# Routing sums moved behind the logits, and the experts' second choice written to the output, in a graph and expert layer

### Which function is being tuned?

```python
x = x + gnn(xn, ...) + mix(xn, ...)               # x1 below
xn = layernorm(x) * gamma + beta
logits = xn @ Wr + br                             # 8 experts
top_vals, top_idx = top_k(logits, 2)
w = softmax(top_vals)
for e in range(8):
    h = gelu(xn @ W1[e] + b1[e])                  # 256 -> 512
    y = y + (h @ W2[e] + b2[e]) * w_full[..., e]  # 512 -> 256
return x + y
```

### Which lines change?

In the routing stage, the identity matmuls of pair i+1 are issued behind the logits of pair i-1, instead of those of pair i ahead of them. In the expert stage, the second choice's blocks gather the x1 rows into SBUF, add them to the weighted output on VectorE, and store the sum to the output's rows by indirect DMA; the copy of x1 at the end is removed.

```diff
                 if not below(i, 2):
                     rank(i - 2, (u - 2) % DEPTH)
-                sum_rest(i, u)
                 if not below(i, 1):
                     logits(i - 1, (u - 1) % DEPTH)
-
+                if not (isinstance(i, int) and i == PAIRS - 1):
+                    sum_rest(i + 1, (u + 1) % DEPTH)
+
+            sum_rest(0, 0)
             over_fours(pe, body)
...
-            whole = N // 16 * 16
-            lines = 16 * (whole // 16 // 11)
-            sp.dma_start(out[0:lines * 11, :].rearrange("(a b) d -> a (b d)", b=11),
-                         scratch["x1"][0:lines * 11, :].rearrange("(a b) d -> a (b d)", b=11)).then_inc(s_out, 16)
-            sp.dma_start(out[lines * 11:N, :], scratch["x1"][lines * 11:N, :]).then_inc(s_out, 16)
-            sp.wait_ge(s_out, 32)
...
                 for c in range(2):
-                    nc.vector.tensor_scalar(y[:, s, c, :], y[:, s, c, :], share[:, s, c:c + 1], None,
-                                            ALU.mult).then_inc(s_y, 1)
+                    if m == 0:
+                        nc.vector.tensor_scalar(y[:, s, c, :], y[:, s, c, :], share[:, s, c:c + 1], None,
+                                                ALU.mult).then_inc(s_y, 1)
+                    else:
+                        dve.wait_ge(s_old[s][c], 16 * (k - BLOCKS // 2) + 16)
+                        nc.vector.scalar_tensor_tensor(out=y[:, s, c, :], in0=y[:, s, c, :], scalar=share[:, s, c:c + 1],
+                                                       in1=before_y[:, s, c, :], op0=ALU.mult, op1=ALU.add).then_inc(s_y, 1)
...
+            def gather(k, s):
+                q = 2 * k + s
+                if isinstance(k, int) and k == BLOCKS // 2 and s == 0:
+                    for ss in range(2):
+                        for c in range(2):
+                            pool.wait_ge(s_add[ss][c], 16 * (BLOCKS // 2))
+                            pool.nop(nofuse=True)
+                pool.wait_ge(s_share, q + 1)
+                pool.nop(nofuse=True)
+                for c in range(2):
+                    pool.indirect_dma_start(before_y[:, s, c, :], None, scratch["x1"][:, :],
+                                            bass.IndirectOffsetOnAxis(ap=node[:, s, c:c + 1], axis=0)
+                                            ).then_inc(s_old[s][c], 16)
+
             def body(k, s, m):
                 q = 2 * k + s
+                if m == 1:
+                    gather(k, s)
                 for c in range(2):
                     pool.wait_ge(s_y, 2 * q + c + 1)
                     pool.nop(nofuse=True)
...
-                    pool.indirect_dma_start(scratch["x1"][:, :],
-                                            bass.IndirectOffsetOnAxis(ap=node[:, s, c:c + 1], axis=0),
-                                            y[:, s, c, :], None, compute_op=ALU.add).then_inc(s_add[s][c], 16)
+                    at = bass.IndirectOffsetOnAxis(ap=node[:, s, c:c + 1], axis=0)
+                    if m == 0:
+                        pool.indirect_dma_start(scratch["x1"][:, :], at, y[:, s, c, :], None,
+                                                compute_op=ALU.add).then_inc(s_add[s][c], 16)
+                    else:
+                        pool.indirect_dma_start(out[:, :], at, y[:, s, c, :], None, bounds_check=N - 1,
+                                                oob_is_err=False).then_inc(s_add[s][c], 16)
```

More of the change, by code:

```diff
@@ L1707, in expert_phase @@
         y = sb("x_y", [P, 2, 2, D])
+        before_y = sb("x_before", [P, 2, 2, D])
         gamma = sb("x_gamma", [P, HALF])
@@ L1725, in expert_phase @@
         s_add = [[sem(f"x_added{s}{c}") for c in range(2)] for s in range(2)]
-        s_out = sem("x_out_stored")
+        s_old = [[sem(f"x_before{s}{c}") for c in range(2)] for s in range(2)]
         block = ctx.enter_context(nc.Block())
```

### What did one profiled run look like?

The page is one execution under the profiler, slowest core; times in us unless marked ns, Lnnn a source line. Parts: engine busy times, 40 slices in busy tenths (PEclk is TensorE's granted clock), DMA queues, the critical chain, the costliest instruction groups (busy, mean ns, idle before and its releaser), DMA issues. The chain is left out here.

```text
span 4947.6 us, 83828 instructions
## 1 busy us (share of the span) xinstructions
PE 3722.4 (75%) x16502; PEld 2928.5 (59%) x16634; DVE 2244.0 (45%) x10240; ACT 1246.0 (25%) x2628; POOL 3233.9 (65%) x2248
## 2 busy tenths in 40 slices
PE   4776777777777778788887788876366639999995
PEld 3565555555555556666666666654233328888885
DVE  4445444444444445555555555554366632222221
ACT  0222222222222222222222222222011114444442
POOL 1335888888888888888888888888344424444442
PEclk8998888888888888888888888887555559999998
DMA  6995777777777777777777777776866646666666
GB/s 193 344 335 90 99 97 96 98 97 96 100 96 96 99 97 104 109 104 105 106 105 109 108 104 105 106 96 79 234 215 215 212 132 140 143 144 145 144 142 181
DMA packets 631665, 670.39 MB, mean 135 GB/s; under 512 B 64743, under 2 KB 586179, under 8 KB 631361
## 3 DMA queue, kind: packets, MB, share of 16 engines
q0 software_dynamic: 293040, 312.13, 47.1%
q1 hardware_dynamic: 324992, 348.48, 23.1%
q10 hardware_dynamic: 13584, 9.24, 0.7%
HBM read 268.15 MB, written 414.27 MB: 138 GB/s over the span
## 5 line engine op out<-in xcount | busy, mean ns | idle before, releaser
L825 POOL DMA_INDIRECT agg<-msg,sidx x1664 | 2575.1, 1548 | 543.0 <-issue 383.7
L1027 PE MATMUL bank<-rows,Cmat 128*128 (+1 forms) x3328 | 1026.2, 449 | 126.5 <-issue 85.6
L1179 ACT COPY msg<-bank 128x512 f32<-128x512 f32 x832 | 486.9, 585 | 2240.2 <-DMA agg<-msg,sidx 1959.6
L1027 PEld LDWEIGHTS bank<-rows,Cmat 128*128 128x128 f32 x3328 | 689.6, 223 | 339.0 <-issue 248.4
L893 DVE SCALAR_TENSOR_TENSOR sidx<-seen_sum,trash,srcf 128x4 int32<-128x4 f32 x416 | 92.8, 223 | 1453.5 <-DMA agg<-msg,sidx 1453.2
L1888 POOL DMA_INDIRECT x_rows_and_trash<-x_y,x_node x224 | 345.1, 1541 | 544.0 <-DVE x_y L1872 494.2
L1012 PE MATMUL bank<-Emat,pick 128*128 128x128 f32 x3328 | 529.9, 311 | 143.1 <-DVE seen L880 94.6
L876 DVE TENSOR_SCALAR Emat<-bank,srcf,wtf 128x128 f32<-128x128 f32 x1664 | 565.1, 400 | 0.0
L1012 PEld LDWEIGHTS bank<-Emat,pick 128*128 128x128 f32 x3328 | 510.4, 225 | 47.9 <-issue 17.3
L880 DVE SCALAR_TENSOR_TENSOR seen<-bank,srcf,prior 128x128 f32<-128x128 f32 x1664 | 479.8, 342 | 0.0
L1387 POOL DMA_INDIRECT expert_table<-r_z,r_pos x196 | 204.6, 1044 | 316.9 <-DVE r_pos L1492 265.0
(11 more groups left out here) (241 smaller groups left out, 4034.2 us busy)
## 6 DMA issues: line engine op xcount, KB each, us to landing
x_w<-in_L_ffn_W_dram SPq DMA_DIRECT2D x112, 512.0 KB, 4.8
agg<-zeros SPq DMA_DIRECT2D x196, 256.0 KB, 5.2
r_agg<-agg SPq DMA_DIRECT2D x196, 256.0 KB
x_zin<-expert_table SPq DMA_DIRECT2D x112, 259.0 KB, 5.0
rows<-h_rows SPq DMA_DIRECT2D x208, 128.0 KB
agg<-msg,sidx POOLq DMA_INDIRECT x1664
xn_rows<-xnr POOLq DMA_DIRECT2D x49, 256.0 KB, 4.7
xn_turned<-xnT POOLq DMA_DIRECT2D x49, 256.0 KB, 4.8
```

The lines of the kernel that those rows point to most:

```text
L825: pool.indirect_dma_start(scratch["agg"][r][:, :], bass.IndirectOffsetOnAxis(ap=sidx[:, j:j + 1], axis=0), msg[:, j % (2 * BATCH), :], Non ...
L1027: mm = nc.tensor.matmul(M[p][:, (q % 2) * D:(q % 2 + 1) * D], Cmat[:, b % 2, q, :], rows[:, bass.ds(slot, 1), :], start=True, stop=True)
L1179: nc.scalar.copy(msg[:, at:at + 2, :].rearrange("p q c -> p (q c)"), M[p][:, :]).then_inc(s_msg, 1)
```

### What were the times without the change?

| what | us |
|---|---|
| median of 3 executions | 4953.96 (4953.55 to 4956.38) |
| the profiled execution, its own time | 4949.16 |
| its span | 4947.6 |
| one pair of the routing stage (start of L1415 at 3700.16, next at 3709.96) | 9.80 |
| one block of the expert stage (start of L1801 at 4882.40, next at 4889.75) | 7.35 |
| 3600 to 3800, routing: TensorE busy, VectorE busy, of 200 us | 128.48, 122.98 |
| 4480 to 4900, experts: TensorE busy, GpSimd busy, of 420 us | 416.82, 176.75 |

### What was expected?

It took TensorE's ring to bound a routing pair, at 7.6 us, and the experts' gather ring to about equal TensorE's block. 4954 less 103 (routing) and 29 (experts) gave 4822 us; it predicted 4820, within 4780 to 4868.

### Did it help?

New time over old: 0.9756, so faster.

The changed kernel takes 4833.88 us (median of 4, 4827.11 to 4841.97) against 4955.02 before: 0.9756 of the time, with a 95% interval of 0.9737 to 0.9775, or 121 us less. The profiled execution took 4841.97 us, its span is 4840.4.

The account below looks back on a forecast made before the run.

Parts of the forecast that it names:

- The idle time that goes in routing: Routing stage: VectorE's 2.74 us idle per pair before its third addition goes when the sum runs one pair ahead.
- What bounds the pair then: Routing stage: TensorE's own ring, about 7.7 us against VectorE's 7.06; 7.1 to 7.9 us per pair expected.
- The copy that goes: End of the expert stage: the final copy, from 4904.49 to the span's end at 4947.6, is saved, 43 us.
- The ring of the gathers: Expert second half: output, two scatters, gather, landing, next output take 7.0 to 7.8 us; costs 8 us over 56 blocks.

### Why was the prediction right in its total and wrong in one of its two halves?

The forecast was 4820 us, a gain of 103 us in the routing stage and of 29 us in the expert stage; the kernel took 4833.9 us, 121 us less than before. The main cause of the outcome is the sum of the next pair's accumulators on TensorE: with that edit alone the kernel took 4839.0 us, 0.9772 of the time before (0.9755 to 0.9788). The expert edit added nothing that is clear of the noise: with both edits the ratio is 0.9756 (0.9737 to 0.9775).

- **The idle time that goes in routing: right.** The forecast took VectorE's wait of 2.74 us per pair as the price of the old order, and that a sum issued one pair ahead removes it. The wait is gone, a pair in the loop fell from about 9.8 to 7.31 us, and the stage from 483.3 to 368.2 us.
- **What bounds the pair then: wrong, by a little.** The forecast put TensorE's ring of turn, features, logits and sum at about 7.7 us above VectorE's 7.06, and took 7.6 us. With the sum moved ahead of the logits, which hides the features behind it, the stage took 367.8 us, just as long; in both orders TensorE waits for VectorE and VectorE never over 0.3 us for anybody. VectorE bounds, at 7.31 us, which is why the stage gave 115 us and not 103. Its operations fill about 6.1 us of that (215.98 us busy in 260); the rest is short waits for its own results and gaps whose cause the traces don't name. The transfers' share rose from 0.64 to 0.89, close to the 0.85 of the forecast, without holding the pair.
- **The copy that goes: right.** 43 us were forecast; the end behind the last first-layer matmul is 39.9 us shorter.
- **The ring of the gathers: the step that failed.** The forecast let a gather land in 3 to 3.8 us, for which it had no row, and made the ring (the loop of steps in which each waits for the one before: output, store, gather, next output) 7.0 to 7.8 us, at 0.15 us a block over TensorE's 7.35. In the profiled execution the second half's blocks took 8.4 us on the mean, and the stage 57 us more, so that the copy's gain was given back and 17 us with it. The term that was mis-sized is the landing, and for a reason that wasn't thought of: the 512 KB weight load of a coming block is issued within 0.2 us of the second gather (median), and beside it the gather takes 4.46 us from issue to use. The ring, traced from one second addition to the next, is then 0.9 us to GpSimd's start, 1.3 for the second store, 1.3 for the first gather, 4.5 for the second and 0.5 for the addition: 8.5 us. With 2.84 us in the fourth place it is 6.8, under TensorE's 7.35.
- **What shows it.** Without the weight loads in the second half, a kernel that goes on with stale weights and is of use for this measurement only, every block there took 7.35 us and the kernel 4785.9 us; from second gather to use it was 2.82 us. In the changed kernel itself the last three second gathers, behind the last weight load, took 2.69 to 2.75 us. With the loads kept but each gather issued a block earlier, so that nobody waits for its landing, it took 4795.7 us, and the stage 837.0 us instead of 878.1. And with the expert edit alone the same code went slowly for some ten blocks, then 45 at 7.35 us, with the weight loads some 4.5 us ahead of the second gathers. There its time was 4942.6 us in the median, but from 4904 to 4967 in ten executions. That either gait keeps itself up, since a late gather delays the output, the output the loads, and the loads then meet the next gather, is a reading of the order of waits and wasn't tried by itself; what tips an execution from one into the other is open.
- **A third piece outside the sum.** The profiled execution reached the routing stage 13.1 us earlier, in code that the diff doesn't touch. In the other profiled runs with either edit the start of the first sum lay 2 to 12 us earlier. GpSimd's indirect DMAs of that stage took 1.543 us each in the profiled runs with the expert edit, 1.548 in the two without, which is 8 us over 1,664 of them. Why is open.

So the total came out near in part by luck: in the profiled executions routing gave 12 us more than forecast and the stage ahead 13, while the experts' part missed by 46 us the other way, and the median execution was 8 us faster than the profiled one.

The Trainium skill, "DMA: Bandwidth & Descriptors", section "Issuing engines are not separate DMA queues", says that transfers started from SyncE's and GpSimd's queues run on the same 16 DMA engines and interleave. The runs fit this, with the 2.84 and 4.46 us above. The same page of the Trainium skill, section "Anatomy of one DMA — SWDGE (gpsimd) path", puts a transfer issued from GpSimd at 2.0 us plus its bytes over 436 GB/s, by which 128 KB are an estimated 2.3 us. The undisturbed 2.8 us from issue to use, of which 0.97 is GpSimd's own work on it, agree with that roughly; the 4.5 us beside a weight load don't.

### What carries over to other kernels?

When a step of one engine is awaited in each round by another, issue it a round ahead: 2.5 us of 9.8 went here with no work saved, and the next bound was the other engine's own chain. A load that depends on an index known a block earlier belongs a block earlier too; put into the ring of output, store and next gather, it has to land within what the ring leaves, and here the same gather landed in 2.84 or 4.46 us by what else was in flight. Where a ring is that close to the main engine's block, look at the distances between blocks one by one: with the expert edit alone a mean of 7.59 us hid two gaits, one of which cost nothing.

### What did the hardware show beyond that?

An indirect DMA of 128 rows of 1 KB kept GpSimd for 0.98 us as a gather, 1.01 us as a store with a bounds check, and 1.55 us as an addition. So replacing two additions by two gathers and two stores raised GpSimd's time per block only from 3.1 to 4.0 us. One 512 KB load beside a gather of 128 KB lengthened the gather from 2.84 to 4.46 us, although the DMA engines' mean share in that stretch was only 0.52; the stretch without those loads had 0.35. The quick gait of the expert edit alone, with its weight loads at another point of the block, had 0.58 from 4560 to 4880, and its gather still took 2.84 us. A low mean share says little about one transfer that is waited for.
